# Attention and the output projection in one written-out block, the projection of a query tile two steps behind its scores

## The chip, the cores and the metric

One core of a Trainium2 chip. The metric is the time of the whole kernel on the device in microseconds (us), the median of several runs. All data is 32-bit float, unless said otherwise.

## What is computed

The input x is 2 sequences of 2048 tokens with 256 channels. The kernel computes one layer: a state-space mixer, then a feed-forward part with attention whose projections are mixtures of 8 experts, then a mixture of 8 expert networks. The change lies in the attention part. Its reference, cut to what matters:

```python
q = einsum('btc,ech,bte->bth', n1, q_proj, rw)      # k and v in the same way, h = 128
scores = einsum('bth,bsh->bts', q, k) * scale       # causal: s <= t
attn = einsum('bts,bsh->bth', softmax(where(causal, scores, -inf)), v)
attn_out = einsum('bth,ehc,bte->btc', attn, o_proj, rw)   # 8 experts e, c = 256
hs = x + attn_out
```

The last sum is the output projection with its experts: each token's 128 values are multiplied by eight matrices of 128 x 256, and the eight results are added into hs with the token's weights rw.

## The kernel before

The kernel is a row of blocks. Inside a block each engine has its own program in order, and the engines wait for one another on semaphores; between two blocks all engines meet. The mixer of both sequences comes first (it ends at about 3084 us of the profile), then a written-out block that makes q, k and v (QKV), then attention, then the output projection, then the experts.

**Attention.** A query tile is 128 tokens. There are NT = 16 in a sequence and NTA = 32 in all. Query tile r of a sequence looks at key tiles 0 to r, in groups of up to four key tiles (512 columns, one PSUM bank): 1 group for r up to 3, then 2, 3 and 4. A register loop runs over the two sequences (L1415 on TensorE), and the 16 query tiles are written out within it. TensorE's order is scores(0), then for r = 1 to 15 scores(r), outputs(r-1), and at the end outputs(15). `scores` (L1379) multiplies the query tile with its key tiles into the four banks of `pss` and adds the causal mask to the last one as a bf16 product. VectorE takes the maximum of each group (`part_max`, L1450), of the groups (`top`) and the bias (`nbias`, L1456). ScalarE takes the exponents from `pss` (`pb`, L1439) with their sums. `outputs` (L1394) turns the weights of each group by TensorE into one of two PSUM buffers `a_pst` (L1401). Even groups are copied to `pT` by ScalarE (L1427), odd ones by VectorE (L1358). Then come the products with the values into one of two banks `a_pso` (L1409, two passes for each key tile), which VectorE scales into `attn` (L1470). GpSimd copies each query tile to `qs` beforehand (L1375).

**Output projection.** A register loop over pairs of query tiles p = 0, 1 (L1508). GpSimd copies a tile of `attn` to `ab` (L1503), TensorE turns it (L1512), ScalarE copies it to `aT` (L1530). TensorE then multiplies it with `wp`, the eight matrices side by side, in four products of 512 columns, two experts each (L1519, two passes each). They go to the four banks of `psp`, by n % 2 and by p. VectorE adds the experts into hs (L1541), alternating between the two tiles:

```python
for e in range(NE):
    n, off = divmod(e * C, BANK)
    for p in range(2):
        dve.wait_ge(s_m, i * NP + (2 * n + p + 1 + 2 * NP))
        dve.wait_ge(s_d, i * NE + (2 * e + p - 1 + 4 * PER))
        nc.vector.scalar_tensor_tensor(out=tile(hs, i + p), in0=psp[:, n % 2, p, off:off + C], ...)
```

The transfer of `wp` (1 MB) is issued at the start of the attention block (L1349), and only the projection waits for it (L1507). PSUM has eight banks; attention uses all eight, the projection six.

Of the kernel before, what the change touches and what calls it, by code (L numbers as in the profile page):

```python
# [44 lines left out]
def adaln_mamba_moe(nc, t, out, dbg=None):  # L45
# [21 lines left out]
    with ExitStack() as whole:  # L67
# [969 lines left out]
        with ExitStack() as ffn:  # L1037
            hs = sb(ffn, "hs", [P, NTA * C])
            vec = sb(ffn, "vec", [P, 4, C])
            with ExitStack() as att:  # L1040
# [276 lines left out]
                attn = sb(att, "attn", [P, NTA * HD])  # L1317
                wp = sb(att, "wp", [P, NE * C])
                s_wp = sem("wp")
                with ExitStack() as ph:  # L1320
                    qs = [sb(ph, f"qs{p}", [P, P]) for p in range(2)]
                    pb = [sb(ph, f"pb{p}", [P, T]) for p in range(2)]
                    pT = [sb(ph, f"pT{p}", [P, NT, P]) for p in range(2)]
                    cmask = sb(ph, "cmask", [P, P])
# [7 lines left out]
                    rinv = sb(ph, "rinv", [P, NTA])  # L1332
                    pss = psum(ph, "pss", [P, CH * BANK])
                    pst = [psum(ph, f"a_pst{x}", [P, TPC, P]) for x in range(2)]
                    pso = [psum(ph, f"a_pso{p}", [P, BANK]) for p in range(2)]
                    s_qs, s_s, s_d, s_bias, s_e, s_tp, s_pv, s_ri, s_o, s_mask = (
                        sem("a_" + n) for n in ("qs", "s", "d", "bias", "e", "tp", "pv", "ri", "o", "mask"))
                    s_c = [sem(f"a_c{x}") for x in range(2)]


                    groups = [[(s, min(s + TPC, r + 1)) for s in range(0, r + 1, TPC)] for r in range(NT)]
                    base = [sum(len(x) for x in groups[:r]) for r in range(NT + 1)]
                    assert base[NT] % 2 == 0
                    FREE_S, FREE_E = CH + 1, CH
# [6 lines left out]

                    def copy_group(eng, b, r, c, x, copy):

                        s0, s1 = groups[r][c]
                        n = b * base[NT] + (base[r] + c)
                        eng.wait_ge(s_pv, b * NT + (r + 1))
                        eng.wait_ge(s_tp, n + 1)
                        copy(pT[r % 2][:, s0:s1, :], pst[x][:, 0:s1 - s0, :]).then_inc(s_c[x], 1)  # L1358

                    @block.gpsimd  # L1360
                    def _(pool):
# [7 lines left out]
                        pool.sem_inc(s_s, FREE_S)  # L1369
                        with pool.Fori(0, B) as b:  # L1370
                            for r in range(NT):

                                used = base[r - 1] if r else base[NT - 1] - base[NT]
                                pool.wait_ge(s_s, b * base[NT] + (used + FREE_S))
                                nc.gpsimd.tensor_copy(qs[r % 2][:], tile(qT, b * NT + r, P)).then_inc(s_qs, 1)  # L1375

                    @block.tensor
                    def _(pe):
                        def scores(b, r):  # L1379
                            pe.wait_ge(s_qs, b * NT + (r + 1))  # L1380
                            for c, (s0, s1) in enumerate(groups[r]):
                                before = base[r - 1] if r else base[NT - 1] - base[NT]
                                if r == 0 or c < len(groups[r - 1]):
                                    pe.wait_ge(s_e, b * base[NT] + (before + c + 1 + FREE_E))
                                diagonal = s1 == r + 1
                                last = nc.tensor.matmul(pss[:, s0 * P:s1 * P], qs[r % 2][:],
                                                        kT[:, ds(b * T + s0 * P, (s1 - s0) * P)],
                                                        start=True, stop=not diagonal)
# [5 lines left out]
                        def outputs(b, r):  # L1394

                            for c, (s0, s1) in enumerate(groups[r]):
                                pe.wait_ge(s_e, b * base[NT] + (base[r] + c + 1 + FREE_E))
# [418 lines left out]
```

## Time and profile before

| | |
|---|---|
| time, median of 3 runs | 4311.93 us (4309.93 to 4312.72) |
| the profiled execution, time and span | 4310.86 us and 4309.1 us |
| busy of the span: TensorE, VectorE, ScalarE, GpSimd | 90%, 80%, 66%, 57% |
| granted TensorE clock, mean | 0.957 of 2.4 GHz |
| attention stage | 3484 to 3698 us |
| output projection | 3698 to 3825 us |
| experts | 3825 us to the end |

Times in the views are us from the start of the span. A row of a timeline shows start, length, engine, line of the kernel, operation with what it writes and reads, and the count; in brackets stands how long the engine was idle ahead of it and what ended that. PE is TensorE, PEld its weight loads, DVE VectorE, ACT ScalarE, POOL GpSimd, SPq the queue that issues transfers. A granted clock of 1.00 is 2.4 GHz and 0.50 is 1.2 GHz.

### The profile page before, as it was taken

How to read it: one execution, taken by the hardware profiler on the slowest of the kernel's cores; microseconds unless marked ns; L12 is line 12 of the kernel's file. 1: busy time of each engine (PE TensorE's matmuls, PEld its weight loads, DVE VectorE, ACT ScalarE, POOL GpSimd, SP SyncE). 2: the span in 40 equal slices, each digit the busy share in tenths (PEclk: the TensorE clock that was granted, in tenths of full speed). 3: DMA queues.
4: the chain of work that ended last, by engine and by line, in shares of the span. 5: the costliest groups of instructions: out<-in, count | busy, mean ns of one | idle time of the engine just before them, and what ended most of it. 6: DMA issues, size and time to landing. Idle time of an engine off the chain costs nothing. (4 is left out here: it accounts for less than half of the span.)

```text
span 4309.1 us, 79495 instructions
## 1 busy us (share of the span) xinstructions
PE 3859.3 (90%) x25872; PEld 3186.1 (74%) x25872; DVE 3464.8 (80%) x4221; ACT 2831.7 (66%) x5697; POOL 2467.3 (57%) x650
## 2 busy tenths in 40 slices
PE   4689999999999857799999999998699988989999
PEld 2289999999999733799999999997455555446666
DVE  6789999999999657899999999997477544664443
ACT  2689999999999526899999999996111123123332
POOL 1189999999999621799999999997000000000000
PEclk7799999999999977899999999999799999999999
DMA  2021222222222201222222222222200000010000
GB/s 76 34 54 54 54 54 54 56 56 55 54 54 54 69 20 44 44 54 56 56 54 54 54 54 54 56 56 65 54 1 1 1 11 1 0 39 10 10 11 10
DMA packets 103896, 176.98 MB, mean 41 GB/s; under 512 B 9297, under 2 KB 31441, under 8 KB 102737
## 3 DMA queue, kind: packets, MB, share of 16 engines
q1 hardware_dynamic: 103760, 175.44, 16.1%
q8 instruction: 53, 0.87, 0.1%
q14 instruction: 83, 0.67, 0.1%
HBM read 161.78 MB, written 13.63 MB: 41 GB/s over the span
## 5 line engine op out<-in xcount | busy, mean ns | idle before, releaser
L918 DVE TENSOR_TENSOR_SCAN hst<-dA,hlast,dBu 128x512 f32<-128x512 f32 x2048 | 2430.6, 1259 | 53.4 <-POOL hc L898 29.6
L898 POOL TENSOR_TENSOR hc<-hst,cbc 128x2048 f32<-128x2048 f32 x512 | 2334.9, 4561 | 166.1 <-DVE hst L918 145.6
L840 ACT ACTIVATE dA<-xd,a_neg 128x512 f32<-128x512 f32 x2048 | 1304.9, 708 | 0.0
L788 PE MATMUL dBu<-dg,duT 128*128 128x128 f32 x8192 | 1251.1, 275 | 0.0
L788 PEld LDWEIGHTS dBu<-dg,duT 128*128 128x128 f32 x8192 | 1077.7, 192 | 0.0
L796 PE MATMUL yT<-ident,hc 128*128 128x128 f32 x8192 | 980.5, 273 | 8.1 <-POOL hc L898 8.1
L796 PEld LDWEIGHTS yT<-ident,hc 128*128 128x128 f32 x8192 | 913.4, 141 | 9.1 <-POOL hc L898 9.1
L786 PE MATMUL dBu<-ident,dBT 128*128 128x128 f32 x4096 | 811.7, 280 | 120.2 <-DVE hst L918 97.8
L832 ACT ACTIVATE dBT<-duT,bT 128x512 f32<-128x512 f32 x1024 | 684.2, 716 | 170.2 <-PE dBu L788 165.7
L786 PEld LDWEIGHTS dBu<-ident,dBT 128*128 128x128 f32 x4096 | 489.8, 141 | 218.4 <-DVE hst L918 205.6
L1118 PE MATMUL psq<-wq,n1T 128*128 128x384 f32 x1024 | 348.4, 491 | 6.4 <-DVE q_acc L1273 5.6
L832 ACT ACTIVATE dg<-ident,bT 128x128 f32<-128x128 f32 x1024 | 347.6, 387 | 0.0
L1752 DVE SCALAR_TENSOR_TENSOR hs<-psm,rw,hs 128x256 f32<-128x256 f32 x256 | 112.0, 479 | 242.2 <-PE psm L1623 242.2
L1785 POOL TENSOR_TENSOR resid<-resid,hs 128x1024 f32<-128x1024 f32 x8 | 18.8, 2351 | 461.9 <-DVE hs L1773 461.9
L1118 PEld LDWEIGHTS psq<-wq,n1T 128*128 128x128 f32 x1024 | 188.8, 191 | 126.4 <-DVE q_acc L1273 10.7
L1612 PE MATMUL psg<-n2T,w 128*128 128x512 f32 x512 | 233.2, 599 | 1.4 <-DMA w<-in_w 1.4
L1623 PEld LDWEIGHTS psm<-w,inter 128*128 128x128 f32 x1024 | 194.6, 190 | 53.3 <-issue 30.1
L1623 PE MATMUL psm<-w,inter 128*128 128x256 f32 x1024 | 231.3, 379 | 0.0
L1362 POOL MEMSET cmask<- 128x128 f32 x1 | 0.2, 205 | 401.4 <-POOLq L1044 401.4
L1273 DVE SCALAR_TENSOR_TENSOR q_acc<-psq,rw,q_acc 128x384 f32<-128x384 f32 x224 | 138.3, 617 | 106.5 <-PE psq L1118 99.6
L731 POOL TENSOR_TENSOR u<-u,xd 128x1024 f32<-128x1024 f32 x16 | 37.6, 2348 | 249.8 <-DVE xd L722 249.8
L1612 PEld LDWEIGHTS psg<-n2T,w 128*128 128x128 f32 x512 | 95.4, 192 | 96.7 <-issue 93.8
(217 smaller groups left out, 2764.5 us busy)
## 6 DMA issues: line engine op xcount, KB each, us to landing
cbc<-c_dram SPq DMA_DIRECT2D x256, 512.0 KB, 4.9
u_dram<-u SPq DMA_DIRECT2D x8, 1024.0 KB, 3.9
ur<-u_dram SPq DMA_DIRECT2D x8, 1024.0 KB, 6.6
resid<-in_x SPq DMA_DIRECT2D x8, 512.0 KB, 7.5
w<-in_w SPq DMA_DIRECT2D x4, 1024.0 KB, 10.2
out<-resid SPq DMA_DIRECT2D x8, 512.0 KB, 2.9
wq<-in_qkv SPq DMA_DIRECT2D x6, 512.0 KB, 7.5
wmod<-in_wmod SPq DMA_DIRECT2D x1, 1536.0 KB, 6.7
```

Of the source, the lines that this page charges most:

```text
L786: last = nc.tensor.transpose(dst, dBT[q][:, i, cols], ident[:])
L788: last = nc.tensor.matmul(dst, duT[:, c * TPC + i, cols], dg[q][:, i - NC, :], start=True, stop=True)
L796: last = nc.tensor.matmul(yT[:, i, m * P:(m + 1) * P], hc[q][:, m, i * P:(i + 1) * P], ident[:], is_transpose=True, start=first and m == 0 ...
L832: last = nc.scalar.activation(dst, src, ACT.Copy, scale=bT[:, c * TPC + i, ds(n, 1)])
L840: nc.scalar.activation(dA[q][:, m, :], xd[:, m, c * BANK:(c + 1) * BANK], ACT.Exp, scale=a_neg[:, m, ds(n, 1)]).then_inc(s_dA, 1)
L898: nc.gpsimd.tensor_tensor(hc[w][:], hst[w][:], cbc[r][:, w, :].unsqueeze(1) .to_broadcast([P, ND, BANK]), ALU.mult).then_inc(s_hc, 1)
L918: nc.vector.tensor_tensor_scan(hst[q][:, m, :], dA[q][:, m, :], dBu[f][:, j, :], hlast[:, m, n:n + 1], ALU.mult, ALU.add).then_inc(s_scan, 1)
L1118: last = nc.tensor.matmul(psq[:, e % RING, 0:QKV], n1T[:, k, i * P:(i + 1) * P], wq[:, k, e, :], start=(k == 0), stop=(k == KC - 1))
L1273: nc.vector.scalar_tensor_tensor(out=acc[p][:], in0=psq[:, e % RING, 0:QKV], scalar=w_e, in1=acc[p][:], op0=ALU.mult, op1=ALU.add).then_in ...
L1612: last = nc.tensor.matmul(psg[at % UNITS][:], w1[:, k, e, m * P:(m + 1) * P], n2T[:, k, c * BANK:(c + 1) * BANK], start=(k == 0), stop=(k ...
L1623: last = nc.tensor.matmul(psm[:, e % 2, i, :], inter[e % 2][:, m, i * P:(i + 1) * P], w2[:, m, e, :], start=(m == 0), stop=(m == KI - 1))
L1752: nc.vector.scalar_tensor_tensor(out=tile(hs, at), in0=psm[:, e % 2, i, :], scalar=rw[:, 1, at * NE + e:at * NE + e + 1], in1=tile(hs, at) ...
```

## The change

Both blocks become one, without register loops: a step i runs from 0 to NTA + 1 over all 32 query tiles, both sequences in one row. In step i TensorE issues the scores of tile i, turns the output of tile i-2, then alternately turns a group of weights of tile i-1 and issues one of the four projection products of tile i-2, and last the products of tile i-1 with the values. The copies on GpSimd are gone: the scores read the query tile where it is, and the scaled output goes into one of two small buffers `at`. There is one PSUM buffer for turned weights (two before), one bank `a_pso` for the output and the turned output (two before), and two banks `psp` (four before). ScalarE copies all groups of turned weights; its order is the turned output of i-2, the first group of i-1, the exponents of i, the other groups of i-1. VectorE's order is maxima and bias of i, the eight sums of i-2, the inverse sum of i-1 and the scaling of its output. Each of the eight sums waits for the one before it, as all go into the same tile of hs. TensorE waits for `wp` at the start of the block. The core of the diff:

```diff
-                    pst = [psum(ph, f"a_pst{x}", [P, TPC, P]) for x in range(2)]
-                    pso = [psum(ph, f"a_pso{p}", [P, BANK]) for p in range(2)]
+                    pst = psum(ph, "a_pst", [P, TPC, P])
+                    pso = psum(ph, "a_pso", [P, BANK])
+                    psp = psum(ph, "psp", [P, 2, BANK])
...
+                        def turn_weights(i, c):
+                            s0, s1 = groups[i][c]
+                            n = base[i] + c
+                            pe.wait_ge(s_e, n + 1)
+                            if n:
+                                pe.wait_ge(s_c, n)
+                            for s in range(s0, s1):
+                                last = nc.tensor.transpose(pst[:, s - s0, :], pb[i % 2][:, s * P:(s + 1) * P], ident[:])
+                            last.then_inc(s_tp, 1)
...
+                        def turn_output(i):
+                            pe.wait_ge(s_o, i + 1)
+                            nc.tensor.transpose(pso[:, HD:HD + P], at[i % 2][:], ident[:]).then_inc(s_t, 1)
+
+                        def project(i, n):
+                            pe.wait_ge(s_at, i + 1)
+                            if i * NP + n >= 2:
+                                pe.wait_ge(s_add, (i * NP + n - 1) * PER)
+                            nc.tensor.matmul(psp[:, n % 2, :], aT[i % 2][:], wp[:, n * BANK:(n + 1) * BANK],
+                                             start=True, stop=True).then_inc(s_m, 1)
+
                         pe.wait_ge(s_mask, 4)
-                        with pe.Fori(0, B) as b:
-                            scores(b, 0)
-                            for r in range(1, NT):
-                                scores(b, r)
-                                outputs(b, r - 1)
-                            outputs(b, NT - 1)
+                        pe.wait_ge(s_wp, 16)
+                        for i in range(NTA + 2):
+                            if i < NTA:
+                                scores(i)
+                            if i >= 2:
+                                turn_output(i - 2)
+                            count = len(groups[i - 1]) if 1 <= i <= NTA else 0
+                            for c in range(max(count, NP)):
+                                if c < count:
+                                    turn_weights(i - 1, c)
+                                if i >= 2 and c < NP:
+                                    project(i - 2, c)
+                            if count:
+                                weighted_values(i - 1)
...
+                        for i in range(NTA + 2):
+                            if i >= 2:
+                                keep_output(i - 2)
+                            count = len(groups[i - 1]) if 1 <= i <= NTA else 0
+                            if count:
+                                keep_weights(i - 1, 0)
+                            if i < NTA:
+                                exponents(i)
+                            for c in range(1, count):
+                                keep_weights(i - 1, c)
...
+                        def combine(i, n):
+                            dve.wait_ge(s_m, i * NP + n + 1)
+                            for x in range(PER):
+                                e = n * PER + x
+                                if e:
+                                    dve.wait_ge(s_add, i * NE + e)
+                                nc.vector.scalar_tensor_tensor(
+                                    out=tile(hs, i), in0=psp[:, n % 2, x * C:(x + 1) * C],
+                                    scalar=rw[:, 0, i * NE + e:i * NE + e + 1], in1=tile(hs, i),
+                                    op0=ALU.mult, op1=ALU.add).then_inc(s_add, 1)
+
+                        for i in range(NTA + 2):
+                            if i < NTA:
+                                softmax_bias(i)
+                            if i >= 2:
+                                for n in range(NP):
+                                    combine(i - 2, n)
+                            if 1 <= i <= NTA:
+                                inverse_sum(i - 1)
+                                scale_output(i - 1)
```

## Rows read from the trace of the kernel before

**Rows 1.** the table of stretches; columns: length, then busy us (and instructions) of each engine, TensorE's granted clock, DMA share, GB/s
```profile
3484.00:3500.00 16.00, 10.84 (x37) 6.36 (x38) 5.78 (x23) 3.24 (x10) 2.49 (x10) 0.68 0.20 66
...
3560.00:3580.00 20.00, 17.98 (x110) 12.87 (x109) 9.47 (x22) 8.67 (x25) 0.59 (x2) 1.00 0.00 1
...
3484.00:3698.00 214.00, 174.04 (x1008) 125.72 (x1008) 98.78 (x280) 72.66 (x200) 10.20 (x36) 0.94 0.02 6
...
3698.00:3825.00 127.00, 117.91 (x288) 51.70 (x288) 106.77 (x256) 7.46 (x33) 8.87 (x40) 1.00 0.00 0
```

**Rows 2.** timeline of the start of attention: start us, us, engine, line, operation
```profile
3483.82 0.37 SPq L1349 DMA_DIRECT2D wp<-in_o_proj  x1
...
3485.53 0.48 PE L1386 MATMUL pss<-kT,qs 128*128 x2 [2.67 <-POOL qs L1375]
...
3488.42 0.31 PE L1390 MATMUL pss<-cmask_b,ident_b 128*128 128x128 bf16 x1
```

**Rows 3.** timeline, first matmul of the projection and last sums
```profile
3699.28 7.13 PE L1519 MATMUL psp<-wp,aT 128*128 128x512 f32 x16 [0.30 <-ACT aT L1530]
...
3822.58 1.80 DVE L1541 SCALAR_TENSOR_TENSOR hs<-psp,rw,hs 128x256 f32 x4
```

**Rows 4.** waits in 3484 to 3700: us in total, times, longest
```profile
PE a_pso L1409 <- ACT pT L1427: 15.2, 22, 0.9
```

**Rows 5.** timeline, one turn of the projection's loop
```profile
3706.24 0.38 PE L1512 MATMUL o_pst<-ident,ab 128*128 128x128 f32 x2
...
3707.05 7.13 PE L1519 MATMUL psp<-wp,aT 128*128 128x512 f32 x16 [0.42 <-ACT aT L1530]
...
3708.46 0.48 DVE L1541 SCALAR_TENSOR_TENSOR hs<-psp,rw,hs 128x256 f32 x1 [0.54 <-PE psp L1519]
...
3709.38 6.30 DVE L1541 SCALAR_TENSOR_TENSOR hs<-psp,rw,hs 128x256 f32 x15 [0.43 <-PE psp L1519]
...
3714.01 0.38 PE L1512 MATMUL o_pst<-ident,ab 128*128 128x128 f32 x2
```

**Rows 6.** timeline of attention, scores of 15 key tiles and what follows
```profile
3561.87 3.39 PE L1386 MATMUL pss<-kT,qs 128*128 x8
...
3562.93 0.69 DVE L1450 TENSOR_REDUCE part_max<-pss 128x1 f32<-128x512 f32 x1 [0.39 <-PE pss L1386]
...
3565.15 1.04 PE L1401 MATMUL a_pst<-ident,pb 128*128 128x128 f32 x8
...
3565.79 0.60 ACT L1427 ACTIVATE pT<-a_pst 128x512 f32<-128x512 f32 x1 [4.63 <-PE a_pst L1401]
...
3566.44 1.10 PE L1401 MATMUL a_pst<-ident,pb 128*128 128x128 f32 x6 [0.25 <-ACT pT L1427]
...
3568.18 3.36 PE L1409 MATMUL a_pso<-va,pT 128*128 x28 [0.63 <-ACT pT L1427]
...
3571.38 3.60 PE L1386 MATMUL pss<-kT,qs 128*128 x8
```

**Rows 7.** timeline, VectorE's bias and ScalarE's exponents
```profile
3566.13 0.15 DVE L1456 TENSOR_SCALAR nbias<-top 128x1 f32<-128x1 f32 x1
...
3578.68 0.70 ACT L1439 ACTIVATE pb<-pss,nbias 128x512 f32<-128x512 f32 x1
...
3579.34 0.70 ACT L1439 ACTIVATE pb<-pss,nbias 128x512 f32<-128x512 f32 x1
```

**Rows 8.** timeline of VectorE in the stage before, sums chained by a wait
```profile
3347.24 2.78 DVE L1273 SCALAR_TENSOR_TENSOR q_acc<-psq,rw,q_acc 128x384 f32<-128x384 f32 x4
...
3349.94 0.61 DVE L1269 TENSOR_SCALAR q_acc<-psq,rw 128x384 f32<-128x384 f32 x1
```

**Rows 9.** timeline, the turn between the two sequences
```profile
3592.21 0.29 DVE L1450 TENSOR_REDUCE part_max<-pss 128x1 f32<-128x128 f32 x1 [2.78 <-issue]
...
3593.51 1.22 PE L1386 MATMUL pss<-kT,qs 128*128 x2 [4.30 <-ACT pb L1439]
```

**Rows 10.** view of the projection weights, their transfer
```profile
DMA to landing us min/median/max: 5.6/5.6/5.6
```

More of the change, by code:

```diff
@@ L1368, in _, with scores @@
                         nc.gpsimd.tensor_copy(ident_b[:], ident[:]).then_inc(s_mask, 1)
[L1369 to L1375, printed above, removed]
                     @block.tensor
                     def _(pe):
[L1379 to L1384, printed above, removed]
+                        def scores(i):
+                            b, r = divmod(i, NT)
+                            for c, (s0, s1) in enumerate(groups[i]):
+                                if i and c < len(groups[i - 1]):
+                                    pe.wait_ge(s_e, base[i - 1] + c + 1)
                                 diagonal = s1 == r + 1
-                                last = nc.tensor.matmul(pss[:, s0 * P:s1 * P], qs[r % 2][:],
-                                                        kT[:, ds(b * T + s0 * P, (s1 - s0) * P)],
+                                last = nc.tensor.matmul(pss[:, s0 * P:s1 * P], qT[:, i * P:(i + 1) * P],
+                                                        kT[:, b * T + s0 * P:b * T + s1 * P],
                                                         start=True, stop=not diagonal)
@@ L1408, in outputs, with weighted_values @@
+                        def weighted_values(i):
+                            b, r = divmod(i, NT)
+                            pe.wait_ge(s_c, base[i + 1])
+                            if i:
+                                pe.wait_ge(s_at, i)
                             for s in range(r + 1):
[L1409 to L1410 removed]
+                                last = nc.tensor.matmul(pso[:, 0:HD], pT[i % 2][:, s, :],
+                                                        va[:, (b * NT + s) * HD:(b * NT + s + 1) * HD],
@@ new lines, in exponents @@
+                        def exponents(i):
+                            act.wait_ge(s_bias, i + 1)
+                            if i >= 2:
+                                act.wait_ge(s_tp, base[i - 1])
+                                act.wait_ge(s_ri, 2 * (i - 1))
+                            for c, (s0, s1) in enumerate(groups[i]):
+                                nc.scalar.activation(pb[i % 2][:, s0 * P:s1 * P], pss[:, s0 * P:s1 * P], ACT.Exp,
+                                                     bias=nbias[:, i % 2:i % 2 + 1], scale=SCALE,
+                                                     accum_out=part_sum[i % 2][:, c:c + 1]).then_inc(s_e, 1)
```

176 lines of the change are left out of this document (42 added, 134 removed).

## The prediction

> **What bounds the kernel now.** Read first the table of stretches [rows 1]. The change replaces two stages that stand one behind the other: attention (3484 to 3698 us, TensorE busy 174.0 of 214 us) and the projection with its expert sum (3698 to 3825 us, TensorE 117.9 and VectorE 106.8 of 127 us). The state-space part before and the experts behind it are untouched. From the first score matmul at 3485.53 [rows 2] to the end of the last expert sum at 3824.38 (3822.58 + 1.80, rows 3) they take 338.85 us. Then read the waits of the attention stage [rows 4]: TensorE stands most for ScalarE's copies of the turned weights (15.2 us, 22 times), and each query tile has a chain scores, maximum, bias, exponents, turned weights, copy, weighted values. The stage is bound by TensorE with holes. The projection has both engines nearly full: one turn of its loop (two tiles) runs from 3706.24 to 3714.01, 7.77 us [rows 5], so 3.9 us a tile. TensorE's busy time of both is 292 us: with no holes at all the gain would be 339 - 292 = 47 us. The question is how many holes the new order keeps.
>
> **The change, part by part.** Query tile r (0 to 15 in each of two sequences) has r+1 key tiles. In step i TensorE issues scores(i), the turned output of i-2, then alternately turned weights of i-1 and projection pairs of i-2, then weighted values of i-1. Prices from before:
> - scores: from first matmul to the turned weights behind them 3.28 us for 15 key tiles (3561.87 to 3565.15) and 3.49 for 16 [rows 6]: 0.215 a key tile, + 0.06 for the mask.
> - turned weights: 8 in 1.04 us, 0.27 one alone: 0.11 each. ScalarE's copy starts 0.64 after the first of them (3565.15, 3565.79), takes 0.60, and the buffer is free again 1.29 us after (3566.44) [rows 6].
> - weighted values: 28 passes from 3568.18 to 3571.38, 0.23 us a key tile [rows 6].
> - a projection matmul of 512 columns: two passes. 16 passes take 7.13 us with 0.59 for the last, so 0.87 each [rows 5]; one that begins after a wait has passes 0.52 and 0.43 apart, I take 0.95. Its result reaches VectorE 1.07 us after the start, as a score group's does (3561.87, 3562.93, rows 6), or 1.12 after a wait.
> - turned output to first projection: 3706.24 to 3707.05, 0.81 us, its copy on ScalarE between [rows 5]. With VectorE's hand-over 0.86.
> - bias: 3565.15 to 3566.13 and 0.15, 1.13 us for 15 key tiles [rows 6, 7]; with the last group full and ScalarE's hand-over I take 1.3 us from scores to exponents. These are 0.66 apart (3578.68, 3579.34) [rows 7].
> - the expert sum: 8 operations a tile. Before they alternate between two tiles: 15 in 6.30 us, 0.42 apart [rows 5]. Now all 8 add into the same tile and each waits for the last. No row has that at 256 elements; the nearest is the same operation at 384 elements with the same chained wait: four in 2.78 us, (2.78 - 0.62) / 3 = 0.72 apart, 0.10 beyond its own 0.62, while the next one that does not depend on them starts 0.54 after the fourth [rows 8]. So 0.48 + 0.10 = 0.58 us each, 4.64 a tile (before 3.3). Bounds: 0.42 (chaining free) and 0.72 (the row itself); 0.58 is nearest, as the row's length and gap are taken apart.
>
> By the Trainium skill, page "VectorE: DVE Perf Modes", section "The DRAIN you can't avoid", chained VectorE operations pay the pipeline flush with or without semaphores: "the semaphore costs nothing extra here". By it the chained operations would stand as far apart as the unchained ones, and the sum would come out as the rival of the free chain below. The q_acc rows disagree, with 0.72 against 0.54 us.
>
> Removed with the block: the copies of the queries and of the attention output on GpSimd (hidden before, but for the first), the change of block (about 2 us before the first projection at 3699.28 [rows 3]), and the loop turn between the sequences, where VectorE takes up finished scores only at 3592.21, 2.78 us idle, and TensorE waits 4.30 us [rows 9]. Moved from VectorE to ScalarE: half the copies of turned weights.
>
> Added: TensorE now waits for the projection weights before its first score. The transfer is issued at 3483.82 and lands 5.6 us later [rows 2, 10], so the first score moves from 3485.53 to 3489.45: +3.9 us, paid in full, since nothing runs then.
>
> Now one step. E is the moment at which the last of scores(i) is issued and the turned output of i-2 can follow.
>
> Small tiles, r of 0 to 3: VectorE goes round. Scale of the output done at D; turned output, copy, first projection at D+0.86; its result at D+1.98; 8 sums to D+6.62; the two projection buffers make the third and fourth matmul wait for sums, which puts them on the same beat, +0.1; inverse sum (hidden in part) and scale, 0.20 + 0.35: the round is 7.3 us. TensorE's work in it is 5 to 6 us.
>
> Middle, r of 4 to 8: TensorE closes the round, but the sums hold its projections: first at E+0.86, sums of unit 0 from 1.98 to 3.14, third projection 3.18, sums of unit 1 to 4.30 (4.48 for r=8), fourth 4.34 to 5.29; then weighted values 0.23r and scores(i+1) 0.215(r+2)+0.06. Results 7.6, 8.0, 8.5, 8.9, 9.5.
>
> Large, r of 9 to 15: ScalarE's order holds TensorE. It copies the first group of turned weights, then takes all exponents of the new tile, then copies the second group. For r=15: exponents from E+1.3 on, last one read at E+4.0, copy to E+4.6, third group of turned weights at E+4.66, while TensorE was free at E+2.9. So 1.75 us of new wait. Then 0.44 + 0.87 + 0.33 + 0.87 bring the weighted values to E+7.15, and 3.44 more end them at 10.6; the scores of the next sequence's first tile need 0.3, but its turned output waits for the scale: 11.2. In the same way r=9 to 14: third group at 3.85, 3.9, 3.95, 4.45, 4.5, 4.55, weighted values from 5.7, 5.8, 6.0, 6.6, 6.8, 6.9, rounds 10.2, 10.8, 11.4, 12.4, 13.0, 13.7. For r=14 before: 9.51 us (3561.87 to 3571.38) and 3.9 of projection = 13.4 against 13.7: at the large tiles nothing is gained.
>
> The sum: r=4 to 15 is 125.2 us a sequence. First sequence: E of tile 0 at 3489.8; two tiles without a projection, 2.6 as before (3485.53 + 0.32 to 3488.42, rows 2) and an estimated 3.4 for one key tile more: 6.0; r=2, 3: 14.6; 3.0 for the half clock in which they begin (0.68 granted in 3484 to 3500, a mixture of 1.2 and 2.4 GHz, rows 1); 125.2: 3638.6. Second: r=0, whose step carries the 16 key tiles of the last tile before, 10.0; three at 7.3; 125.2: 3795.7. Tail: turned weights and weighted values of the last tile with the projection before it 9.95, then 0.86 + 1.12 + 4.64: 3812.3. Against 3824.38 that is 12.1 us less. In terms: +3.9 at the start, about -6 at the turn between sequences, -2 at the block change, and the rest small gains in the middle tiles. The profiled execution took 4310.86 us (span 4309.1), the median of the runs is 1.07 above it: 4310.86 - 12.1 + 1.07 = 4299.8.
>
> **The rivals.**
> 1. The free chain: 0.42 us per sum. Rounds of the small tiles fall from 7.3 to 6.2 (five of them), the fourth projection of the middle ones comes 0.7 earlier (ten), the tail 1.3: 14 us more gained, 4286 us. For it: unchained rows at 0.42. Against it: the q_acc rows. Chance 0.13. The page named above is of this side.
> 2. The hand-overs eat it: one more wait of 0.4 us in each of 32 steps (a projection restarted after each VectorE wait, the copy of the output queued on ScalarE) is 12.8 us: 4312 us, case range 4308 to 4320, no change to measure. The chain at its upper bound of 0.72 us would do the same: 8 x 0.14 = 1.1 us in each of eight small tiles and about 0.6 in ten middle ones, 15 us. For it: the result in the loop reached VectorE 1.41 us after the matmul (3707.05, 3708.46), not 1.07, which I put down to the loop's register work. Against: that work is gone. Chance 0.21.
> 3. Slower, by the clock: TensorE stays at 1.2 GHz in the small tiles. The start of the first sequence shows it: 0.68 granted in 3484 to 3500, with TensorE busy 10.8 of 16 us, against 1.00 in the projection [rows 1]. A small tile's TensorE work, about 5.2 us, becomes 10.4, +3.0 on 7.3; on eight tiles, less the 3.0 taken, +21: 4321 us. It decides from seven such tiles on. Against: TensorE's gaps there are now 0.6 us at most, and it ran at 1.00 in 3560 to 3580 with gaps of 0.25 and 0.64 us (before 3566.44, and 3567.54 to 3568.18) [rows 1, 6]. Chance 0.12.
> 4. More gained than in 1 (ScalarE's new wait at the 14 large tiles absent, 14 x 1.2 = 17 us): 0.06. Anything else slower: 0.03.
>
> **How the numbers follow.** My own sum, 4291 to 4308 us, has 0.45; 0.31 of it lies under 4303.3. It allows for 0.25 us either way in each of the 32 steps, which also covers a sum 0.03 us cheaper or dearer than 0.58. About 0.2% (8.6 us, 4303.3 to 4320.5) is what a measurement here can tell from no change. Faster: 0.31 + 0.13 + 0.06 = 0.50. The same: 0.14 + 0.21 = 0.35. Slower: 0.15. The range 4283 to 4320 takes in rivals 1 and 2 and leaves out 0.18.
>
> **What would show each step.** The first score at 3489.4, its wait put down to the transfer; the sums 0.58 apart when they follow each other without a wait; a wait of TensorE for ScalarE's copy of the second group, 1 us at r=9 rising to 1.75 at r=15; rounds of 7.3 us at r of 1 to 3 with VectorE never idle over 1.2 us; clock 1.00 from the third tile on; no hole at the turn between the sequences; the experts begin near 3813. I am wrong if the chain is free, if the clock stays down behind the start, or if TensorE waits more than 1.2 us for sums in tiles over r=8.

## The result, and the profile after

The changed kernel takes 4294.99 us (median of 6 runs, 4293.4 to 4296.82) against 4311.89 us (median of 6 runs of the kernel before): a ratio of 0.9961, with a 95% interval of 0.9949 to 0.9973. That is 16.9 us or 0.39% faster. The forecast was 4299.8 us.

The profiled execution has a span of 4291.6 us. Upstream of the change the two traces differ by 1.2 us (the transfer of `wp` is issued at 3485.04, before at 3483.82 [rows 2]), so all stages are measured below from that issue to the end of the last expert sum. Before it is 3824.38 - 3483.82 = 340.6 us [rows 2, 3]. After it is 3808.06 - 3485.04 = 323.0 us, 17.5 less. This length is called the stage. It is read from one profiled execution of each kernel. The start and the end in the timeline after, which answer to [rows 2, 3]:

```profile
3485.04 0.37 SPq L1348 DMA_DIRECT2D wp<-in_o_proj  x1
...
3490.87 0.76 PE L1369 MATMUL pss<-kT,qT 128*128 128x128 f32 x2 [6.78 <-DMA wp<-in_o_proj]
```

```profile
3805.95 2.11 DVE L1497 SCALAR_TENSOR_TENSOR hs<-psp,rw,hs 128x256 f32<-128x256 f32 x4 [0.17 <-PE psp L1406]
...
3808.71 1.41 DVE L1678 BATCH_NORM_STATS2 st<-hs 128x6 f32<-128x256 f32 x4 [0.65 <-POOL n_rank L1747]
```

The first score now waits for the transfer and starts 5.83 us after its issue, not 1.71. The experts' first operation comes 0.65 us behind the last sum, as before.

The table of stretches after (length, busy us of TensorE, its weight loads, VectorE, ScalarE and GpSimd, granted clock, DMA share, GB/s) answers to [rows 1]:

```profile
3485.00:3501.00 16.00, 8.07 (x20) 4.11 (x21) 3.86 (x15) 2.58 (x9) 1.03 (x4) 0.57 0.21 66
...
3500.00:3520.00 20.00, 18.20 (x67) 8.75 (x65) 15.94 (x42) 3.55 (x11) 0.00 (x0) 1.00 0.00 0
...
3485.00:3809.00 324.00, 289.23 (x1296) 165.83 (x1296) 199.79 (x497) 98.55 (x273) 1.36 (x12) 0.98 0.01 4
```

TensorE is busy 289 of 324 us. Before it was 292 us in both stages together, of 339. It does the same work with 35 us of holes instead of 47. Behind the start the granted clock is 0.50 in 3491 to 3499, and 1.00 in 3500 to 3520, in the small tiles.

The waits of the stage (us in total, times, the longest) say which holes are left. They answer to [rows 4]:

```profile
DVE hs L1497 <- PE psp L1406: 60.4, 92, 2.1
...
PE a_pst L1384 <- ACT pT L1432: 17.2, 14, 1.7
...
PE pss L1369 <- DMA wp<-in_o_proj: 6.8, 1, 6.8
...
PE psp L1406 <- DVE hs L1497: 3.8, 13, 0.4
...
PE a_pso L1393 <- ACT pT L1432: 0.4, 1, 0.4
```

ScalarE's copies now hold the turned weights (17.2 us, 14 times, up to 1.7), no longer the weighted values (0.4 against 15.2 us). VectorE waits 60.4 us for projections, most of it at tiles where TensorE sets the pace. TensorE waits for VectorE's sums in only 13 places, 3.8 us.

**A small tile**, the round of r = 2 in the second sequence, from one scaled output (`at`) to the next:

```profile
3653.10 0.35 DVE L1488 TENSOR_SCALAR at<-a_pso,rinv 128x128 f32<-128x128 f32 x1
...
3653.51 0.33 PE L1400 MATMUL a_pso<-ident,at 128*128 128x128 f32 x1 [0.82 <-DVE at L1488]
...
3653.87 0.28 ACT L1438 ACTIVATE aT<-a_pso 128x128 f32<-128x128 f32 x1 [5.89 <-PE a_pso L1400]
...
3654.20 1.98 PE L1406 MATMUL psp<-wp,aT 128*128 128x512 f32 x4
...
3655.36 2.11 DVE L1497 SCALAR_TENSOR_TENSOR hs<-psp,rw,hs 128x256 f32<-128x256 f32 x4 [1.07 <-PE psp L1406]
...
3656.51 2.20 PE L1406 MATMUL psp<-wp,aT 128*128 128x512 f32 x4 [0.33 <-DVE hs L1497]
...
3657.65 2.11 DVE L1497 SCALAR_TENSOR_TENSOR hs<-psp,rw,hs 128x256 f32<-128x256 f32 x4 [0.17 <-PE psp L1406]
...
3660.05 0.35 DVE L1488 TENSOR_SCALAR at<-a_pso,rinv 128x128 f32<-128x128 f32 x1
...
3660.46 0.33 PE L1400 MATMUL a_pso<-ident,at 128*128 128x128 f32 x1 [0.38 <-DVE at L1488]
```

VectorE scales until 3653.45. TensorE turns the output at 3653.51, ScalarE copies it, the first projection begins at 3654.20 (D + 0.75), its sums at 3655.36 (D + 1.91). The second four sums end at 3659.76, the next turned output is at 3660.46: a round of 6.95 us. VectorE is idle 1.07 and 0.17 us in it. It is the eight sums that fill the round: 4.40 us from the start of the first to the end of the last. The distances inside one run of sums:

```profile
3655.88 1.07 DVE L1497 SCALAR_TENSOR_TENSOR hs<-psp,rw,hs 128x256 f32<-128x256 f32 x2
```

The second sum starts at 3655.88, 0.52 behind the first. The third starts at 3655.88 + 1.07 - 0.48 = 3656.47, 0.59 behind the second, where the program has two wait instructions instead of one, and where the sums also pass from one bank of `psp` to the other. Before, each waiting only for the sum before the last, they stood 0.42 apart [rows 5], also with two wait instructions each.

**A large tile**, r = 14 of the first sequence. It answers to [rows 6, 7]:

```profile
3611.00 0.28 PE L1400 MATMUL a_pso<-ident,at 128*128 128x128 f32 x1
...
3611.81 0.60 ACT L1432 ACTIVATE pT<-a_pst 128x512 f32<-128x512 f32 x1 [0.22 <-PE a_pst L1384]
...
3612.31 0.68 ACT L1446 ACTIVATE pb<-pss,nbias 128x512 f32<-128x512 f32 x1
...
3614.85 0.62 ACT L1432 ACTIVATE pT<-a_pst 128x512 f32<-128x512 f32 x1
...
3615.61 0.63 PE L1384 MATMUL a_pst<-ident,pb 128*128 128x128 f32 x4 [1.54 <-ACT pT L1432]
...
3618.19 3.29 PE L1393 MATMUL a_pso<-va,pT 128*128 128x128 f32 x28
...
3621.31 3.60 PE L1369 MATMUL pss<-kT,qT 128*128 128x512 f32 x8
...
3624.80 0.28 PE L1400 MATMUL a_pso<-ident,at 128*128 128x128 f32 x1
```

ScalarE copies the first group at 3611.81, takes four exponents from 3612.31, and comes to the second group only at 3614.85. TensorE stands 1.54 us and starts the third group at 3615.61, 4.61 us behind its turned output at 3611.00 (forecast 4.55). The round is 13.80 us (forecast 13.7). From r = 9 to r = 14 of the first sequence the same wait reads 0.77, 0.88, 0.98, 1.33, 1.44 and 1.54 us, and 1.66 us at r = 15 of the second.

**Between the sequences** there is no hole. This answers to [rows 9]:

```profile
3635.60 0.39 PE L1369 MATMUL pss<-kT,qT 128*128 128x128 f32 x2
...
3636.27 0.33 PE L1400 MATMUL a_pso<-ident,at 128*128 128x128 f32 x1 [0.22 <-DVE at L1488]
...
3642.21 3.84 PE L1393 MATMUL a_pso<-va,pT 128*128 128x128 f32 x32
...
3646.55 0.33 PE L1400 MATMUL a_pso<-ident,at 128*128 128x128 f32 x1
```

### The profile page after: what moved, and what is told of

Read it like the earlier page. It is cut to its first block and busy times, and to the rows that moved or that the text cites. A ratio compares the mean times of both kernels' runs of the same rounds, so it can differ in the third digit from the quotient of the medians.

```text
span 4291.6 us, 77908 instructions
## 1 busy us (share of the span) xinstructions
PE 3858.4 (90%) x25872; PEld 3177.3 (74%) x25872; DVE 3458.6 (81%) x4181; ACT 2851.6 (66%) x5737; POOL 2449.6 (57%) x586
```

## The experiments

Ten variants ran. "Stage" is always from the issue of the `wp` transfer to the end of the last sum (in the last two rows, of the addition that joins the two chains).

| kernel | median us | ratio to before, interval | stage us |
|---|---|---|---|
| before | 4310.9 to 4312.9 by session | 1 | 340.6 |
| changed | 4295.0 | 0.9961 (0.9949 to 0.9973) | 323.0 |
| wp_late | 4288.2 | 0.9946 (0.9932 to 0.9960) | 318.4 |
| act_order | 4281.9 | 0.9930 (0.9916 to 0.9943) | 311.2 |
| written_out | 4303.8 | 0.9981 (0.9972 to 0.9990) | 333.6 |
| more_waits | 4300.6 | 0.9973 (0.9963 to 0.9984) | 330.1 |
| unchained | 4287.5 | 0.9946 (0.9931 to 0.9961) | 318.9 |
| no_overlap | 4423.3 | 1.0260 (1.0244 to 1.0276) | 453.4 |
| no_overlap_order | 4407.2 | 1.0216 (1.0199 to 1.0233) | 437.6 |
| both | 4275.6 | 0.9919 (0.9906 to 0.9933) | 305.6 |
| two_chains | 4269.7 | 0.9906 (0.9891 to 0.9921) | 300.7 |
| early_values | 4267.0 | 0.9893 (0.9877 to 0.9910) | 297.0 |

One round differs between these traces although most of the edits don't touch it: r = 2 of the first sequence, in which the clock comes back from 1.2 to 2.4 GHz. It takes 7.50 us in the changed kernel, 7.72 in wp_late, 8.37 in act_order, 7.69 in both, 8.16 in unchained and 9.00 in more_waits. In 3496 to 3500 the granted clock is 0.61 in the changed kernel and 0.50 in act_order. So a difference of about 1 us between two stages can come from there, and the rounds behind it, which repeat within 0.1 us, say more.

**wp_late: is the wait at the start paid in full?**

```diff
                         pe.wait_ge(s_mask, 4)
-                        pe.wait_ge(s_wp, 16)
...
                         def project(i, n):
+                            if i == 0 and n == 0:
+                                pe.wait_ge(s_wp, 16)
                             pe.wait_ge(s_at, i + 1)
```

> TensorE's wait for the projection weights moves from the start of the block to the first projection product. Theory: the wait at the start is paid in full, so the first score starts about 4.2 us earlier against the issue of the transfer (1.7 us after it as in the kernel before, not 5.8), the weights land before the first projection product, and the stage from the transfer's issue to the last sum falls from 323.1 to about 319 us; time 4291 us. Rival: the transfer's memory traffic or the half clock at the start takes the gain back, the stage stays within 1 us of 323 and the time at 4295.

```profile
3485.19 0.49 PE L1369 MATMUL pss<-kT,qT 128*128 128x128 f32 x2 [2.23 <-POOL ident_b L1359]
```

The first score starts 1.27 us after the issue of the transfer (3483.92 in this trace), not 5.83, and the first projection product only at 3492.22, when the weights have landed. The stage fell from 323.0 to 318.4 us, 4.6 against the 4.2 expected, and 4.56 of it stand at the first score. The wait was a plain loss: nothing behind it gave it back. The medians differ by 6.8 us. Of this 1.1 us lies ahead of the block in the two traces, and the rest was not traced.

**act_order: what holds the large tiles?**

```diff
                             for c, (s0, s1) in enumerate(groups[i]):
+                                if c >= 2 and c - 1 < count:
+                                    keep_weights(i - 1, c - 1)
                                 nc.scalar.activation(pb[i % 2][:, s0 * P:s1 * P], ...)
```

> ScalarE copies the second group of turned weights of tile i-1 after two exponents of tile i (not after all), and the third after three. Theory: TensorE's waits for ScalarE's copy at the large tiles (17.2 us in 14 waits in the changed kernel) fall under 4 us, the rounds of tiles 12 to 15 from 12.3 to 13.8 us to 11.3 to 12.8, the stage from 323.1 to about 309 us, time about 4281 us. Rival: the exponents, now later, hold the next tile's scores or the copies of it, the wait only changes its name (TensorE for ScalarE's exponents or VectorE), and the stage loses under 4 us.

```profile
PE a_pst L1384 <- ACT pT L1432: 4.4, 14, 0.3
```

```profile
3610.91 0.60 ACT L1432 ACTIVATE pT<-a_pst 128x512 f32<-128x512 f32 x1
...
3611.39 0.71 ACT L1448 ACTIVATE pb<-pss,nbias 128x512 f32<-128x512 f32 x1
...
3611.66 0.63 PE L1384 MATMUL a_pst<-ident,pb 128*128 128x128 f32 x4 [0.31 <-ACT pT L1432]
```

The wait went from 17.2 to 4.4 us in the same 14 places. The second copy now stands between two exponents and TensorE waits 0.31 us at r = 14, not 1.54. The stage is 311.2 us, 11.8 less (309 was expected). The rounds of r = 9 to 15 fell by 6.4 us in each sequence, from 83.2 to 76.8, which is 12.8 us. The round of r = 2 took 0.9 back, by the clock, and the others stayed within 0.1 us. The exponents, now later, held nothing measurable. So ScalarE's order cost the changed kernel nearly 13 us, while its whole gain was 17.5.

**written_out: how much of the gain is the loops?** The kernel before, only its register loops replaced:

```diff
-                        with pe.Fori(0, B) as b:
+                        for b in range(B):
...
-                        with pe.Fori(0, NTA - 1, 2) as i:
+                        for i in range(0, NTA - 1, 2):
```

and the same on the other engines.

> The kernel before with its two blocks and its order kept, only the register loops of attention and projection written out. Theory: of the gain of 17 us only what belongs to the loops comes: the hole between the two sequences (2.8 us of VectorE, 4.3 us of TensorE) and the later start of the sums, 0.35 us in each of 16 loop turns if they were late on the path, so 5 to 9 us; time 4303 to 4307 us; the rest of the change's gain is overlap. Rival 1: writing out gives all of it, 4295 us. Rival 2: it gives nothing measurable, as the hole is the fetch of instructions, which straight code pays too: 4310 to 4312 us.

```profile
3590.18 0.35 DVE L1470 TENSOR_SCALAR attn<-a_pso,rinv 128x128 f32<-128x128 f32 x1 [3.76 <-PE a_pso L1409]
...
3590.44 0.28 DVE L1450 TENSOR_REDUCE part_max<-pss 128x1 f32<-128x128 f32 x1
...
3591.74 0.67 PE L1386 MATMUL pss<-kT,qs 128*128 128x256 f32 x2 [1.39 <-ACT pb L1439]
```

At the turn between the sequences VectorE takes the maximum at 3590.44, right behind the scaled output at 3590.18, and TensorE waits 1.39 us, not 4.30. The stage is 333.6 us, 7.0 less than before. Neither rival holds: it is not all and not nothing. The two traces also say where the 7.0 us lie. From the products of 16 key tiles of the first sequence to those of r = 3 of the second it is 3607.91 - 3585.11 = 22.8 us before and 3603.19 - 3586.26 = 16.9 written out: 5.9 us at the turn. Only 2.9 of them are the shorter wait. The rest is the clock: before, 0.55, 0.50 and 0.67 were granted in the three stretches of 4 us from 3592 to 3604, and 1.00 written out. The change of block gives 0.7 us and the projection with its loop 2.5. Some 2 us are lost elsewhere in attention, most of it in one place: 24 passes of weighted values at 3549.74 take 4.54 us, with 0.79 granted in 3548 to 3556, where the kernel before takes 2.92 us.

**more_waits: what sets the distance of the sums?**

```diff
                                 e = n * PER + x
+                                dve.wait_ge(s_m, i * NP + n + 1)
+                                dve.wait_ge(s_m, i * NP + n + 1)
                                 if e:
```

> Each of the eight sums of a tile gets two more waits on a semaphore that has long been reached. Theory: the distance of chained sums is set by the number of wait instructions between them: 0.52 us with one, 0.59 with two (as q_acc's 0.10 beyond its length, two waits), so 0.65 with three and 0.72 with four; the rounds of the small tiles grow by 8 x 0.13 = 1.05 us, the middle ones by about half of that, the stage by 8 to 12 us, time 4303 to 4307 us. Rival: waits already reached cost nothing and 0.52 against 0.59 comes from the switch of the PSUM bank; the distances stay at 0.52 and 0.59 and the time at 4295.

```profile
3658.38 2.34 DVE L1499 SCALAR_TENSOR_TENSOR hs<-psp,rw,hs 128x256 f32<-128x256 f32 x4 [1.17 <-PE psp L1406]
```

Four sums take 2.34 us: (2.34 - 0.48) / 3 = 0.62 apart, all alike. Small rounds grew from 6.96 to 7.54 us, those of r = 4 to 8 from 40.9 to 42.4 us in sum, and the stage to 330.1, 7.1 more. About 0.9 of the 7.1 is the clock in the round of r = 2, so the waits cost some 6 us, less than the 8 to 12 expected. Waits that were reached long ago are not free in this chain, so the rival falls. The theory's 0.65 and 0.72 do not hold either: 0.52 with one wait instruction, 0.59 with two, 0.62 with three and with four. The price of a wait instruction is not a constant, and why it levels off was not found. What the change of bank adds to the 0.59 was not separated either; at 0.62 it adds nothing, as all three distances are the same.

**unchained: what would a free chain give?** The odd experts go into a scratch tile that is left out of the result:

```diff
-                                if e:
-                                    dve.wait_ge(s_add, i * NE + e)
+                                if i * NE + e > 1:
+                                    dve.wait_ge(s_add, i * NE + e - 1)
+                                into = side[:] if x else tile(hs, i)
```

> The changed kernel with the odd experts summed into a scratch tile that is left out of the result, so each sum waits for the last but one, not the last. Theory: sums 0.42 us apart instead of 0.52 and 0.59; rounds of the small tiles from 6.96 to about 6.0 us, middle ones 0.6 less, large ones unchanged; stage from 323.0 to about 311 us, time about 4283 us. Rival: TensorE or the hand-over of the projection closes the small rounds too, the stage loses under 5 us.

```profile
3647.24 0.48 DVE L1500 SCALAR_TENSOR_TENSOR hs<-psp,rw,hs 128x256 f32<-128x256 f32 x1 [1.04 <-PE psp L1408]
...
3647.64 0.48 DVE L1500 SCALAR_TENSOR_TENSOR side<-psp,rw,side 128x256 f32<-128x256 f32 x1
...
3649.40 0.48 DVE L1500 SCALAR_TENSOR_TENSOR hs<-psp,rw,hs 128x256 f32<-128x256 f32 x1 [0.42 <-PE psp L1408]
```

```profile
DVE hs L1500 <- PE psp L1408: 71.0, 97, 2.3
```

The sums of one pair stand 0.40 apart and the next pair 0.46 behind (3648.10), with two wait instructions and the other bank. The third pair starts only at 3649.40, behind a wait of 0.42 us for its projection, and in all VectorE waits 71.0 us for projections (60.4 in the changed kernel). Small rounds are 6.46 us, not 6.0, the middle ones 0.2 less, not 0.6, and the stage 318.9, 4.1 less. The rival's bound of 5 us was met with help of the clock: the round of r = 2 is 8.16 us, 0.7 longer than in the changed kernel, and not 0.5 shorter as the other small ones. Without that it would be about 5.3 us less. The mechanism of the rival is what the rounds show: with two buffers a cheaper sum soon meets the next projection, and most of it becomes a wait. The free chain would not have given the 14 us that the prediction's first rival put on it.

**no_overlap: what does the overlap hide?** The changed kernel's buffers, copies and chained sums, but all projections behind the attention of all tiles:

```diff
-                        for i in range(NTA + 2):
+                        for i in range(NTA + 1):
                             if i < NTA:
                                 scores(i)
-                            if i >= 2:
-                                turn_output(i - 2)
...
+                        turn_output(0)
+                        for i in range(NTA):
+                            if i + 1 < NTA:
+                                turn_output(i + 1)
+                            for n in range(NP):
+                                project(i, n)
```

> The changed kernel's block with its buffers, its copies on ScalarE alone and its chained sums, but all projections behind the attention of all tiles; only the attention output of all 32 tiles is kept. Theory: the block's own order is dearer than the one before (second copy behind all exponents: about 2.6 us more a tile over r = 8 and 1.2 in the middle; chained sums 4.4 us a tile against 3.9 of the loop), and it is the overlap that pays for it: attention about 250 us, projection about 142, stage 380 to 400 us against 323.0 of the changed kernel, time 4350 to 4372 us. Rival: the block's order costs little and the overlap gives about what the change gained (10 us): stage near 335 us, time near 4307.

The stage is 453.4 us, 130 more than with the overlap, and 53 beyond the expected range. The projection part was near the forecast: 148 us, 4.6 a tile. The attention part was not, with 305 us against about 250:

```profile
3605.43 0.63 PE L1384 MATMUL a_pst<-ident,pb 128*128 128x128 f32 x4 [2.43 <-ACT pT L1434]
...
3608.08 5.86 PE L1393 MATMUL a_pso<-va,pT 128*128 128x128 f32 x28 [0.53 <-ACT pT L1434]
```

```profile
3560.00:3600.00 40.00, 29.02 (x128) 22.31 (x129) 8.10 (x22) 11.55 (x31) 0.00 (x0) 0.74 0.00 0
...
3484.00:3780.00 296.00, 208.21 (x968) 152.94 (x968) 75.75 (x239) 88.35 (x238) 1.02 (x4) 0.82 0.01 4
```

Of r = 14 the third group of turned weights waits 2.43 us, and then 28 passes of weighted values take 5.86 us, where the changed kernel took 3.29 us (3618.19 above). The granted clock is 0.74 in 3560 to 3600, a mixture of 1.2 and 2.4 GHz, and 0.82 over the attention. The changed kernel has 0.98 over its stage. So the 130 us are not the price of missing overlap alone. The same 544 passes of weighted values are busy 103.9 us here and 66.6 in the changed kernel, 37 us more, and TensorE waits 81.9 us for ScalarE's copies against 17.6, 64 us more.

By the Trainium skill, page "TensorE: Matmul & The Clock Gate", section "Loop structure matters more than you think", a loop nest with a long wait for a transfer ahead of each matmul makes TensorE run cold. The trace agrees in direction, with the 0.74, but here TensorE waited for ScalarE's copies, 0.4 to 2.7 us at a time, and not for a transfer.

**no_overlap_order: is it that one wait that drops the clock?** `act_order`'s edit on top of it.

> The kernel without overlap, with ScalarE's copies taken between the exponents instead of behind them. Its stage without that took 453 us, with 0.74 granted in 3560 to 3600 and weighted values of 28 to 30 passes in 5.9 to 6.2 us instead of 3.4, behind waits of TensorE of 2.4 to 2.7 us for the second copy. Theory: those waits are what drops the clock, so shortening them to about 1 us gives back more than themselves: waits 14 x 1.5 = 21 us, and the halved weighted values of the large tiles, up to 2.6 us in each of some 14, 30 us more; stage about 405 us, time about 4375 us, granted clock in the attention stage over 0.93. Rival: only the waits shrink and the clock stays near 0.8: stage near 432 us, time near 4402.

```profile
3484.00:3690.00 206.00, 148.47 (x703) 106.27 (x704) 58.58 (x192) 66.35 (x182) 1.03 (x4) 0.83 0.02 6
```

The stage is 437.6 us, 15.7 less, and the clock stays at 0.83. The theory falls and the rival holds, near its 432 us. With waits of 0.84 and 1.2 us left between the groups the clock still goes down. The kernel before ran at 1.00 with gaps of 0.25 and 0.64 us [rows 1, 6], and fell to 0.65 in 3656 to 3660, behind waits of 0.91 and 0.90 us, which at the same tile of the first sequence left it at 1.00. In the changed kernel, with projections between two copies, the clock stays at 1.00 in all stretches from 3500 to 3660. That the projections are what keeps it there is the likely reading; no run tests it by itself.

**both, two_chains, early_values: a better version.** `both` is wp_late and act_order together.

> The late wait for the projection weights and ScalarE's interleaved copies together. Theory: different places, so they add: stage 323.0 - 4.6 - 11.8 = 306.6 us, time about 4277 us. Rival: with the third group earlier, the copy of it meets the exponents and the two gains overlap only at the start, which they do not share; a sum under 14 us would say that something else holds the large tiles.

The stage is 305.6 us, near the 306.6 expected. The two gains add: the first score comes as in wp_late, the rounds of r = 9 to 15 are those of act_order (76.8 us), and the 1 us beyond the sum is mostly the round of r = 2, 7.69 us here and 8.37 in act_order.

`two_chains` adds to it a side tile for the odd experts:

```diff
+                                if e == 1:
+                                    if i:
+                                        dve.wait_ge(s_join, i)
+                                    nc.vector.tensor_scalar(side[0][:], psp[:, n % 2, x * C:(x + 1) * C],
+                                        rw[:, 0, i * NE + e:i * NE + e + 1], None, ALU.mult).then_inc(s_add, 1)
+                                    continue
+                                into = side[0][:] if x else tile(hs, i)
...
+                            nc.vector.tensor_tensor(tile(hs, i), tile(hs, i), side[0][:], ALU.add).then_inc(s_join, 1)
```

> Both of them, and the odd experts summed into a side tile that is added to hs behind the scaling of the next output: nine operations, none waiting for the one straight before it. Theory: the 0.1 to 0.17 us that each chained sum pays is worth more than the ninth operation (0.4 us), which stands where VectorE waits for the next projection anyway: 1 us less in each small round, 0.5 in the middle, stage about 297 us, time about 4268 us. Rival: the ninth operation delays the next maximum and takes the gain back: stage 304 to 307 us, time as with both alone.

The stage is 300.7 us, 4.9 less than `both`, with small rounds at 6.46 us. That lies between the theory (297) and its rival (304 to 307): the rounds are those of `unchained`, so the ninth operation is free there and the hand-over of the projections is what remains.

`early_values` puts the weighted values ahead of the fourth projection where a tile has fewer than four groups:

```diff
+                                if 0 < count < 4 and c == 3:
+                                    weighted_values(i - 1)
                                 if i >= 2 and c < NP:
                                     project(i - 2, c)
```

> On top of the kernel with two chains: for tiles with fewer than four groups the weighted values of i-1 stand before the fourth projection product of i-2, and VectorE scales that output before the last two sums; the sum of the two chains moves behind the next tile's bias. Theory: in small and middle tiles TensorE's wait for the sums is filled and the next turned output starts about 1 us earlier, so rounds of r = 1 to 3 fall from 6.46 to about 5.8 us, of r = 5 to 8 by 0.4 to 0.6, large ones not at all: stage from 300.7 to about 294 us, time about 4263 us. Rival: the rounds are closed by VectorE's work (5.3 us and more) and the order costs what it gives: within 2 us of 4269.7.

The rounds of r = 1 to 3 are 5.60, 6.03 and 6.43 us, those of r = 5 to 8 fall by 0.15 to 0.45. The stage is 297.0 us, about half of the expected step. This is the fastest kernel, 0.9893 of the one before.

## Why the prediction was right

It forecast a gain of 12.1 us in the profiled execution; 17.5 came. Its own sum, 4291 to 4308 us, holds the measured 4295.0. The full range of 4283 to 4320 is wide and would have held no change as well, so the rounds are the better test. They went as described: VectorE closes the small ones, ScalarE's order holds the large ones, the start is paid in full. Three sizes were off, the half clock, the sums and with them the middle tiles. One round after the other, in us, from turned output to turned output:

| term | forecast | measured |
|---|---|---|
| issue of the transfer to the first score | 5.6 | 5.8 |
| first score to the turned output of r = 2 | 6.3 | 6.5 |
| r = 2, 3 of the first sequence, with the half clock | 17.6 | 14.8 |
| r = 4 to 8 | 42.5 | 40.9 |
| r = 9 to 15 | 82.7 | 83.2 |
| r = 0 of the second sequence | 10.0 | 10.3 |
| r = 1 to 3 of the second | 21.9 | 20.9 |
| tail | 16.6 | 16.5 |

(r = 4 to 15 counts twice, with 125.2 us each time in the forecast and 124.1 measured. The sums are 328.4 and 323.0.)

Where the 17.5 us come from shows when both kernels are cut at the same products, those of weighted values of 4 key tiles (x8) and of 16 (x32):

```profile
3501.81 1.13 PE L1409 MATMUL a_pso<-va,pT 128*128 x8 [1.32 <-issue]
...
3585.11 3.81 PE L1409 MATMUL a_pso<-va,pT 128*128 x32 [0.90 <-ACT pT L1427]
...
3607.91 1.13 PE L1409 MATMUL a_pso<-va,pT 128*128 x8 [1.32 <-issue]
...
3692.84 3.81 PE L1409 MATMUL a_pso<-va,pT 128*128 x32 [0.90 <-ACT pT L1427]
```

```profile
3517.23 1.05 PE L1393 MATMUL a_pso<-va,pT 128*128 128x128 f32 x8
...
3672.47 1.05 PE L1393 MATMUL a_pso<-va,pT 128*128 128x128 f32 x8
...
3797.46 3.84 PE L1393 MATMUL a_pso<-va,pT 128*128 128x128 f32 x32
```

(The second view is the changed kernel; its first x32 is the one at 3642.21 above. Before, the projection of a tile is counted with (3824.38 - 3699.28) / 32 = 3.91 us and put where the changed kernel does it.)

| part | before | after | gain |
|---|---|---|---|
| issue of the transfer to x8, 3 projections | 18.0 + 11.7 | 32.2 | -2.5 |
| x8 to x32 of the first sequence, 12 projections | 83.3 + 46.9 | 125.0 | 5.2 |
| x32 to x8 of the second, 4 projections | 22.8 + 15.6 | 30.3 | 8.2 |
| x8 to x32 of the second, 12 projections | 84.9 + 46.9 | 125.0 | 6.9 |
| x32 to the last sum, 1 projection | 6.4 + 3.9 | 10.6 | -0.2 |

So about 12 us come from within the sequences, where the projections now lie between attention's steps, and 8 from the turn, less the late start. Of the 6.9 us, 1.6 are a stretch at half clock in the kernel before (24 passes in 4.54 us at 3656.39, and in 2.92 us in the first sequence). The 2 us of the block change don't show: the emptying of the new row of steps takes them back.

- **The start** was right (3.9 us forecast, 4.1 measured against the issue of the transfer), and wp_late shows it paid in full.
- **Mis-sized: the half clock behind the start.** I took 3.0 us; it cost about 0.5. The round of r = 2 was 7.5 us (3497.36 to 3504.86) against 6.96 later, and the clock was at 0.50 up to 3499 and at 0.99 in 3499 to 3503. That is half of the difference of 5.4 us. The 0.5 has luck in it: by the same round it was 1.4 us in act_order. The rival of a clock that stays down is refuted for this kernel, 1.00 in 3500 to 3520. The no_overlap kernels show that the fear had ground, but it sat at the large tiles, where TensorE waits for copies, not at the small ones.
- **Mis-sized: the chained sum.** 0.58 us was taken from the nearest row. It was 0.52 inside a pair and 0.59 between two pairs. The row [rows 8] has two wait instructions before each sum, the new code one before every second. The sum also put 8 x 0.58 and 0.1 for the buffers, 4.74 us, where 4.40 were measured from the first start to the last end: the last sum ends after its own 0.48. So a small round was 6.96 and not 7.3. The middle rounds were each 0.3 shorter (40.9 us for the five, not 42.5), and they do hang on the sums, as with 0.62 between sums (more_waits) they take 42.4. At r = 6 the weighted values began 5.00 us behind the turned output, forecast 5.29. By the Trainium skill, page "VectorE: DVE Perf Modes", section "The DRAIN you can't avoid", "the semaphore costs nothing extra". The measurements of this chain differ, and they decide: 0.40 unchained against 0.52 chained, and 0.62 with waits long reached.
- **ScalarE's order at the large tiles** was right in place and size: third group at 4.61 us against 4.55, waits of 0.77 us at r = 9 to 1.66 at r = 15 against 1 and 1.75, and act_order removed most of it. The remark that nothing is gained at these tiles holds: 13.8 us at r = 14 against 13.4 before.
- **The loops** were put at about 6 us for the turn between sequences and 2 for the change of block. written_out gives 5.9 at the turn and 0.7 at the block change. So the 6 was right in size, with luck in it: the prediction named the waits, and about half of the 5.9 was a TensorE at 1.2 GHz behind the wait of 4.30 us, which it did not name.
- **The first rival** (free chain, 14 us more) was priced too high: unchained gives 4.1 us in the stage, 5.3 without the clock at r = 2, since the wait for the projection takes its place.

The new buffers and ScalarE's order by themselves cost more than the kernel before: no_overlap takes 453 us against 341, although its loops are written out too. The overlap gives 130 us back, the lost clock included, and leaves 17.5. Which of them costs what (one buffer for turned weights instead of two, all copies on ScalarE, the chained sums) no run separates, except for the order of ScalarE.

## What to carry to other kernels

Work out a software-pipelined block as rounds: for each size of tile find the engine that closes the round, and add the hand-overs that it waits for. Then look at the in-order queue of the engine with time to spare (here ScalarE): a copy queued behind a run of exponents cost nearly 13 us where the whole change gained 17.5. Put the wait for an operand at its first use and not at the top of a block, and take the price of chained operations from a row with the same number of wait instructions. And look at the granted clock in each stretch before a difference is put down to an edit: here it moved single rounds by up to 1.5 us.

## What the hardware showed that was not expected

- VectorE, 128 x 256 sums from PSUM, start to start: 0.40 to 0.46 us when each waits only for the sum before the last (0.42 in the kernel before, with two wait instructions each), 0.52 chained with one wait instruction, 0.59 with two, 0.62 with three and four, although all but one of these waits had long been reached.
- In the kernel without the overlap TensorE's clock fell to a mean of 0.74 in 3560 to 3600, where it waited several times a tile for 0.4 to 2.3 us, and stayed near 0.83 over the attention when the longest waits of a tile were cut to about 1.2 us. In the changed kernel, with one such wait of up to 1.66 us a tile and projections between the copies, it was 1.00 in 3600 to 3620. Which of the waits decides was not settled.
- Behind the start, in a round whose code is the same in the changed kernel and in act_order, the full clock came back at different times: 0.61 or 0.50 granted in 3496 to 3500, and 7.50 or 8.37 us for the same round.
